# A new order of the work of one attention batch on TensorE, ScalarE and VectorE

**Trace summary.** How to read it: one execution, slowest core, us unless ns; L and a number is a source line. 1 busy time by engine, 2 the same in 40 slices (tenths; PEclk the granted TensorE clock), 3 DMA queues, 4 the chain that set the end, 5 groups by cost and what they waited for, 6 DMA issues and landing times. The chain is left out here.

```text
span 1870.4 us, 37591 instructions
## 1 busy us (share of the span) xinstructions
PE 1678.5 (90%) x14684; PEld 1357.0 (73%) x14684; DVE 1192.7 (64%) x2834; ACT 950.6 (51%) x1586; POOL 511.2 (27%) x507
## 2 busy tenths in 40 slices
PE   5999999987999898797999999976889999999966
PEld 3777777775887556696777777765768777888755
DVE  6777777745777753587666666655656666666646
ACT  3555555552444543352666666643345665655542
POOL 2111111103445740353111111102442233331013
PEclk9999999987999898899999999986989999999979
DMA  4111111006221020332111111002100010000012
GB/s 144 38 39 39 39 39 39 2 1 186 81 77 32 18 84 1 111 103 62 48 49 49 49 49 49 2 24 87 47 34 34 35 35 34 34 2 2 2 48 79
DMA packets 48103, 89.92 MB, mean 48 GB/s; under 512 B 15713, under 2 KB 36241, under 8 KB 44601
## 3 DMA queue, kind: packets, MB, share of 16 engines
q1 hardware_dynamic: 45736, 80.81, 13.6%
q0 software_dynamic: 2192, 6.72, 1.3%
HBM read 87.04 MB, written 0.48 MB: 47 GB/s over the span
## 5 line engine op out<-in xcount | busy, mean ns | idle before, releaser
L1093 ACT ACTIVATE area<-P 125x448 f32<-125x448 f32 x384 | 204.0, 544 | 261.5 <-PE P L620 261.4
L231 POOL TENSOR_TENSOR C<-area,C 128x750 fp32r<-128x750 f32 x96 | 171.8, 1800 | 532.7 <-ACT C L1037 532.7
L531 PE MATMUL P<-C,ws 128*128 128x500 f32 x864 | 207.4, 395 | 16.9 <-POOL C L231 12.8
L531 PEld LDWEIGHTS P<-C,ws 128*128 128x128 f32 x864 | 160.9, 190 | 55.8 <-issue 20.3
L642 PE MATMUL P<-area,v 125*32 125x112 f32 x4608 | 183.6, 271 | 4.5 <-ACT area L1093 4.5
L1528 DVE COPY area<-P 125x448 f32<-125x448 f32 x192 | 119.1, 621 | 95.7 <-PE P L620 95.7
L598 PE MATMUL P<-K,Qm 32*112 32x500 f32 x1728 | 163.1, 426 | 2.9 <-POOL Qm L249 2.7
L531 PE MATMUL P<-wds,act_b 128*128 128x256 f32 (+1 forms) x876 | 124.3, 294 | 35.0 <-DVE act_b L1714 34.4
L642 PEld LDWEIGHTS P<-area,v 125*32 125x32 f32 x4608 | 102.5, 111 | 72.3 <-issue 45.9
L531 PE MATMUL P<-ws,C 128*125 128x256 f32 x1152 | 149.4, 285 | 3.0 <-DVE flags L1383 1.8
L531 PEld LDWEIGHTS P<-wds,act_b 128*128 128x128 f32 (+1 forms) x876 | 118.9, 199 | 43.9 <-DVE act_b L1714 41.2
(11 more groups left out here) (280 smaller groups left out, 3236.1 us busy)
## 6 DMA issues: line engine op xcount, KB each, us to landing
area<-in_ctxT SPq DMA_DIRECT2D x24, 1500.0 KB, 6.6
wu<-in_up SPq DMA_DIRECT2D x37, 256.0 KB, 2.6
wu<-in_up SPq DMA_DIRECT2D x36, 192.0 KB, 2.8
maskf<-in_mask SPq DMA_DIRECT2D x16, 328.1 KB
wd<-in_down SPq DMA_DIRECT2D x37, 128.0 KB, 2.6
wd<-in_down SPq DMA_DIRECT2D x36, 96.0 KB, 2.5
win<-in_wo SPq DMA_DIRECT2D x1, 2048.0 KB, 11.9
pb<-prT SPq DMA_DIRECT2D x8, 224.0 KB, 3.3
```

The lines of the kernel that those rows point to most:

```text
L231: nc.gpsimd.tensor_tensor(C[:, 1, o, c0:c0 + NCTX // 2], ctxT[:, o, c0:c0 + NCTX // 2], C[:, 0, o, c0:c0 + NCTX // 2].bitcast(F32), ALU.su ...
L531: ins = nc.tensor.matmul(out, w(wi, k), x(xi, k), start=first and j == 0, stop=last and j == 2)
L1093: nc.scalar.activation(PT[0:CT, p % 2, g, 0:4 * PR], P[TURN[g]][0:CT, 0:4 * PR], ACT.Copy).then_inc(sem("pt_act"), 1)
```

**Old kernel.**

| | before |
| --- | --- |
| median of 3 runs | 1870.11 us |
| profiled execution, its own time | 1872.42 us |
| span of its trace | 1870.4 us |
| TensorE matmuls busy | 1678.5 us (90%) |
| VectorE busy | 1192.7 us (64%) |
| ScalarE busy | 950.6 us (51%) |
| GpSimd busy | 511.2 us (27%) |
| TensorE busy in 250 to 300 us (layer 0, steady) | 48.32 of 50 us, granted clock 1.00 |
| TensorE busy in 1500 to 1550 us (layer 3, steady) | 49.21 of 50 us, granted clock 1.00 |
| ScalarE exponential of a pair (line 1084), 112 x 1500 | mean 1548 ns |
| ScalarE copy of a turned bank (line 1093), 125 x 448 | mean 544 ns |
| VectorE copy of a turned bank (line 1528), 125 x 448 | mean 621 ns |

**Computes.**

```python
# per batch: x (56, 256), ctx (1500, 256), 16 heads of 16
q = proj_q(norm(x)).reshape(56, 16, 16)
src = relu(ctx @ W_fc + b_fc) if layer == 3 else ctx
k = (src @ W_k).reshape(1500, 16, 16)
v = (src @ W_v).reshape(1500, 16, 16)
s = einsum("qhd,khd->hqk", q, k) / 4 + mask
o = einsum("hqk,khd->qhd", softmax(s), v)
x = x + tanh(g_xattn[layer]) * out_proj(o)      # then the mixture of experts
```

**Change tried.** Only the order of instructions within a batch, the PSUM banks of some groups, and the waits that follow from them change; no arithmetic does.

- TensorE: each score round stands apart from the turn that used to follow it; the six key groups, which ran as one block after four turns, are spread between the turns; the value matmuls of a pair, which were cut into banks 0 and banks 1 and 2, run as one run of 12, and often two pairs one after the other; `heads_to_rows` comes after all value groups (in layer 3, between the third and the fourth support group of the batch after next).
- ScalarE and VectorE follow that order: copies of turned banks, exponentials, key copies, and score copies, which are cut into pieces of one to three pairs between the copies of turned banks. The leads of the next context are made at the end of a batch.
- Key, value and support groups each have a list of banks of their own in place of the common one.

```diff
@@ -197,7 +197,9 @@
         ATT = {0: 0, 2: 1, 3: 2}
         QBANK = {0: (6, 7), 2: (6, 7), 3: (6, 3)}
         TURN = (4, 6, 7)
-        STEADY = (4, 6, 7, 0, 1, 2)
+        KBANK = (4, 6, 0, 3, 2, 6)
+        VBANK = (4, 7, 4, 2, 1, 3)
+        FBANK = (0, 4, 2, 0, 4, 6)
         HALVES = tuple((i % 2, NCTX // 2 * (i // 2)) for i in range(4))
         GROUPS = tuple((g % 2, g // 2) for g in range(6))
         RINGS = len(S)
@@ -588,8 +590,8 @@
                     if o == 1 and c == 0:
                         pe.wait_ge(sem("v_ready"), 6 * bg + 6)
                         if l == 3 and B + 1 < NB:
-                            pe.wait_ge(sem("sup_hi"), 6 * (B + 2))
-                            pe.wait_ge(sem("sup_mid"), 6 * (B + 2))
+                            pe.wait_ge(sem("sup_hi"), 6 * (B + 1) + 4)
+                            pe.wait_ge(sem("sup_mid"), 6 * (B + 1) + 4)
                     for i, (qi, ki) in enumerate(((0, 0), (0, 1), (1, 0))):
                         for j in range(4):
                             r = slice(32 * j, 32 * j + 32)
@@ -607,43 +609,37 @@
                     for g in range(NCH):
                         if n > 0:
                             bank_waits(TURN[g], n, None)
-                        if p == 0 and g == 0:
-                            pe.wait_ge(sem("v_ready"), 6 * (8 * a + B) + 6)
-                            if l == 3 and B + 1 < NB:
-                                pe.wait_ge(sem("sup_hi"), 6 * (B + 1) + (3 if B else 6))
-                                pe.wait_ge(sem("sup_mid"), 6 * (B + 1) + (3 if B else 6))
-                        if p == 4 and g == 0 and B + 1 < NB:
-                            pe.wait_ge(sem("k_hi"), 6 * (8 * a + B + 1) + 3)
-                            pe.wait_ge(sem("k_lo"), 6 * (8 * a + B + 1) + 3)
+                        if p == 0 and g < 2 and l == 3 and B + 1 < NB:
+                            pe.wait_ge(sem("sup_hi"), 6 * (B + 1) + (5 + g if B else 6))
+                            pe.wait_ge(sem("sup_mid"), 6 * (B + 1) + (5 + g if B else 6))
+                        keys_taken = {(2, 0): 1, (4, 1): 2, (5, 1): 6}.get((p, g))
+                        if keys_taken and B + 1 < NB:
+                            pe.wait_ge(sem("k_hi"), 6 * (8 * a + B + 1) + keys_taken)
+                            pe.wait_ge(sem("k_lo"), 6 * (8 * a + B + 1) + keys_taken)
                         for j in range(4):
                             c0 = CT * (4 * g + j)
                             last = nc.tensor.transpose(P[TURN[g]][0:CT, PR * j:PR * j + PR],
                                                        S[n % RINGS][0:PR, c0:c0 + CT], ident[0:PR, 0:PR])
                         last.then_inc(sem("t_done"), 1)
 
-                def values(B, p, groups):
+                def values(B, p):
 
                     bg = 8 * a + B
                     n = 8 * bg + p
-                    if p == 0 and 0 in groups:
+                    if p == 0:
                         pe.wait_ge(sem("v_ready"), 6 * bg + 6)
                         if bg > 0:
                             pe.wait_ge(sem("o_taken"), bg)
-                    if p == 4 and 0 in groups:
+                    if p == 4:
                         pe.wait_ge(sem("oT_sb"), 2 * bg + 1)
-                    if 0 in groups:
-                        pe.wait_ge(sem("pt_act"), 2 * n + 1)
-                    if 1 in groups:
-                        pe.wait_ge(sem("pt_dve"), n + 1)
-                    if 2 in groups:
-                        pe.wait_ge(sem("pt_act"), 2 * n + 2)
-                    for j in range(4 * groups[0], min(NCT, 4 * groups[-1] + 4)):
+                    pe.wait_ge(sem("pt_act"), 2 * n + 2)
+                    pe.wait_ge(sem("pt_dve"), n + 1)
+                    for j in range(NCT):
                         r, c0 = 32 * ((p + j) % 4), 128 * (j % 4)
                         last = nc.tensor.matmul(P[5][r:r + 32, c0:c0 + PR], v[0:CT, j, 32 * p:32 * p + 32],
                                                 PT[0:CT, p % 2, j // 4, PR * (j % 4):PR * (j % 4) + PR],
                                                 start=j < 4, stop=j >= NCT - 4)
-                    if 2 in groups:
-                        last.then_inc(sem("pv_done"), 1)
+                    last.then_inc(sem("pv_done"), 1)
 
                 def heads_to_rows(B):
 
@@ -659,56 +655,80 @@
 
                 def keys_steady(B, g):
 
-                    bank_waits(STEADY[g], 8 * (8 * a + B - 1) + 4, rounds_before(8 * a + B - 1, 1, 2))
-                    key_group(B, g, STEADY[g])
+                    turned = {0: 2, 1: 4, 5: 5}.get(g, 0)
+                    bank_waits(KBANK[g], 8 * (8 * a + B - 1) + turned, rounds_before(8 * a + B - 1, 1, 2))
+                    key_group(B, g, KBANK[g])
 
                 def values_steady(B, j):
-                    bank_waits(STEADY[j], 8 * (8 * a + B), rounds_before(8 * a + B, 0, 2))
-                    value_group(B, j, STEADY[j])
+
+                    if j == 2:
+                        pe.wait_ge(sem("v_ready"), 6 * (8 * a + B) + 1)
+                    else:
+                        bank_waits(VBANK[j], 8 * (8 * a + B), rounds_before(8 * a + B, 0, 2))
+                    value_group(B, j, VBANK[j])
 
                 def support_steady(B, g):
-                    pe.wait_ge(sem("v_ready"), 6 * (8 * a + B - 1) + g + 1)
-                    support_group(B, g, STEADY[g])
+
+                    if g == 0:
+                        bank_waits(FBANK[g], None, rounds_before(8 * a + B - 1, 0, 2))
+                    elif g < 3:
+                        pe.wait_ge(sem("v_ready"), 6 * (8 * a + B - 1) + (3, 4)[g - 1])
+                    elif g < 5:
+                        pe.wait_ge(sem("sup_hi"), 6 * B + g - 2)
+                        pe.wait_ge(sem("sup_mid"), 6 * B + g - 2)
+                    else:
+                        bank_waits(FBANK[g], 8 * (8 * a + B - 1), None)
+                    support_group(B, g, FBANK[g])
 
                 def batch(B):
 
                     more = B + 1 < NB
-                    for p in range(4):
-                        if p >= 2:
-                            score_round(B, 1, p - 2)
-                        if p:
-                            values(B, p - 1, (0,))
-                        turn(B, p)
-                        if p:
-                            values(B, p - 1, (1, 2))
+                    ahead = l == 3 and B + 2 < NB
+                    score_round(B, 1, 0)
+                    turn(B, 0)
+                    turn(B, 1)
+                    if more:
+                        keys_steady(B + 1, 0)
+                    score_round(B, 1, 1)
+                    values(B, 0)
+                    values(B, 1)
+                    turn(B, 2)
+                    turn(B, 3)
                     score_round(B, 1, 2)
                     if more:
-                        keys_steady(B + 1, 0)
-                    values(B, 3, (0, 1, 2))
-                    if more:
-                        for g in range(1, 6):
-                            keys_steady(B + 1, g)
-                    for p in range(4, 8):
-                        if more and p >= 6:
-                            score_round(B + 1, 0, p - 6)
-                        if p > 4:
-                            values(B, p - 1, (0,))
-                        turn(B, p)
-                        if p > 4:
-                            values(B, p - 1, (1, 2))
+                        keys_steady(B + 1, 1)
+                        keys_steady(B + 1, 2)
+                    values(B, 2)
+                    if more:
+                        keys_steady(B + 1, 3)
+                    turn(B, 4)
+                    if more:
+                        keys_steady(B + 1, 4)
+                        keys_steady(B + 1, 5)
+                    values(B, 3)
+                    if more:
+                        score_round(B + 1, 0, 0)
+                    values(B, 4)
+                    turn(B, 5)
+                    turn(B, 6)
+                    values(B, 5)
+                    if more:
+                        score_round(B + 1, 0, 1)
+                    turn(B, 7)
+                    if more:
+                        values_steady(B + 1, 0)
+                    values(B, 6)
+                    values(B, 7)
                     if more:
                         score_round(B + 1, 0, 2)
-                        values_steady(B + 1, 0)
-                    values(B, 7, (0, 1, 2))
-                    if more:
-                        for j in range(1, 4):
+                        for j in range(1, 6):
                             values_steady(B + 1, j)
+                    if ahead:
+                        for g in range(3):
+                            support_steady(B + 2, g)
                     heads_to_rows(B)
-                    if more:
-                        for j in range(4, 6):
-                            values_steady(B + 1, j)
```

(182 more changed lines are left out.)

**Forecast.** The prediction took TensorE to bound the kernel where the change acts: savings of 34, about 30 and about 20 us (ceiling about 84), less about 37 given back, leave 47 net, so 1823 us, range 1798 to 1864.

**After the run.** The changed kernel takes 1797.17 us (median of 4 runs, 1788.96 to 1801.78); the kernel before, in runs on the same chip, 1869.07 us (1865.52 to 1877.55).

What follows compares the result with a forecast made beforehand.

Steps and rivals of the forecast that it cites:

- later rounds of a half: TensorE's second and third score rounds per half contain unlisted waits; spreading rounds out saves about 30 us.
- The listed waits: At the turns, 17.4 us waiting for last value copies and 16.6 for the previous turn's PSUM copy: 34 us removed.
- Value matmuls in one run: One run of 24 instead of cuts into 8 and 16 saves 0.14 us, six times a batch, about 20 us.
- what was to be given back: New waits made by the new order in the attention batches, together about 37 us of loss.
- half a microsecond a batch: Loss at the next batch's first score round, waiting for the sixth key group's ScalarE copy and VectorE rest.
- The other microsecond a batch: Loss from ScalarE's 1.55 us exponential between a turn's two copies, needed soon by value runs, and similar tight places.
- The ceiling of 84 us: Most the change could save in the attention batches, before new waits: about 84 us.
- the forecast gain of 47: Net saving predicted for the whole kernel after new waits are taken off: 47 us.

**Why the prediction was right in direction and too small.**

The main cause: TensorE was held by the two engines that empty PSUM, VectorE and ScalarE, for the most part inside runs that the profile counts as busy, and the new order puts work between the points at which they meet. With VectorE's score copies halved and nothing moved, the batch of layer 0 fell from 46.43 to 45.12 us; with ScalarE's exponential moved behind its two copies and nothing else, the batch of layer 2 fell from 46.40 to 45.10.

- **VectorE paced the score rounds.** That later rounds of a half were waits and not matmul time was forecast, at 30 us, and it is shown: with only the score copies cut to 250 of 500 columns and nothing moved, the six rounds fell from 6.50 to 5.22 us and the batch by 1.31 us in layer 0 and 1.17 in layer 2. In the changed kernel the rounds take 5.22 us too, and the busy time of all score matmuls fell by 25 us (163.1 to 138.1). With the rounds moved apart, and VectorE's score copies, column means and mask in step, the kernel took 1823.85 us against about 1867.
- **The listed waits cost more than their idle column.** The forecast took 34 us from that column, the idle time that the profile lists ahead of a run, and put what lies beyond it at nothing. Moving the turned heads alone, to cover a listed wait of 0.88 us, shortened the batch by 1.1 us in layers 0 and 2 (1848.68 us). Putting ScalarE's exponential behind both copies of a turn, against two listed waits of 0.39 us, gave 1.3 us in layers 2 and 3 (1844.16 us). A turn broken by the wait is 2.14 us from its start to the value matmuls, a whole one 1.49 or 1.50, so that 0.39 us listed stand for 0.65. The Trainium skill, "TensorE: Matmul & The Clock Gate", section "Step-by-step: what each phase is for", says that the drain of one matmul overlaps the fill of the next and that an isolated one cannot hide it; the 0.26 us beside the listed 0.39 agree with that in kind, and no run here measures a drain by itself.
- **Value matmuls in one run.** Forecast at about 20 us, since a pair's 24 rows in one run take less than cut into 8 and 16; in the changed kernel their time fell by 1.0 us a batch (6.49 to 5.49). But the term was taken as additive, and alone it is worth nothing: with the runs in one piece in the old order the kernel took 1869.96 us, since in layer 0 the score rounds grew by 0.53 us a batch where the values shrank by 0.51. That it counts once VectorE no longer sets the pace is inferred from the two kernels; no run cut the values again in the new order.
- **The step that failed is what was to be given back: 37 us.** The forecast took this from the 84 us of savings, for new waits that the new order would make, and came to 47. Of the 37 us, half a microsecond a batch was for the first score round of the next batch, which must wait for the last key group's copies. It came, and larger: 0.72 us in layer 0 and 0.88 in the others, 17.4 us in all. The other microsecond a batch, for ScalarE's exponential between the two copies of a turn and similar tight places, did not: no steady batch lists a wait of a turn for ScalarE, and the 3.3 us of it in all stand in the first or last batch of a layer. As the order reads, it still has an exponential between two copies, but a key group and a score round (together 2.4 us, from 193.57 to 196.00 us) now stand between the turns and the value matmuls that need the second copy; no run takes them out again.
- **The ceiling of 84 us was also low in one place.** Turns shrank by about 1 us a batch beyond their listed waits (12.34 to 11.38 in layer 0), and were not in the sum. The two turns no longer broken are 0.52 of it; with the 0.25 us in the value groups of layers 0 and 2 that went with the wait ahead of a turn, the price of listed waits beyond their column is about 14 us over 21 batches. The rest of what the turns lost stands where a key group follows a turn (1.23 us from the start of the one to the start of the other, in place of 1.49); about as much, 0.36 us, the key groups grew now that they run in pieces.

An estimate from these figures: 17.4 us given back in place of 37 make 20 us, and the price of the waits beyond their column 14; less 5 us at the rounds (25 in place of 30) and the 3.3 us of the listed waits that stayed, that is about the 25 us between the forecast gain of 47 and the measured 72. The first and last batches of the layers, of which no such account was made, lie beside it.

Do the causes make up the whole? In layer 2, singly measured: 1.17 (score copies halved), 1.10 (heads last) and 1.30 us (exponentials behind both copies), 3.57 of the 3.81 us by which the batch shrank. In layer 0 they are 1.31, 1.08 and 0.66, 3.05 of 4.02; the value runs' 1.0 us and the new wait of 0.72 lie beside them. In layer 3 no run halved the score copies. This adding up is a check of size, not a law, since savings were seen to cancel: rounds apart, value runs in one piece and heads last gave 47 us together, not the 59 that they gave singly (43 + 19 - 3), and the loss is in layer 0. With the score copies halved in layers 0 and 2 and the exponential out of the way besides, these three came to 1804.79 us, 16 of the 24 us that were left to the changed kernel. In layer 3, with whole copies, that kernel's batch stayed 0.96 us above the changed one's, and two turns a batch, waiting for VectorE's copy, cost 0.9 us there. So by size VectorE and ScalarE explain most of the last 24 us as well. But these runs made the engines lighter, which the changed kernel does not; that it gains the same by standing key groups between turns is read from its order. 0.3 us a batch in layer 2 and 0.8 in layer 0, by which the turns of that kernel are above eight times 1.49 us, were not taken apart further.

That fewer changes of kind (of TensorE from one kind of matmul to another) made the time by themselves is not borne out: with the rounds apart, two cuts of the values less a batch were worth 0.24 of the 2.02 us by which layer 0's batch shrank; with four cuts less and nothing else, the time stayed.

**What to carry to other kernels.**

An engine that is 90% busy may still be the one that waits: compare the same run of instructions where it is free and where it is not (a score round of 0.93 against one of 1.46 us), and look at what the engine that empties its PSUM banks does from one meeting to the next (VectorE came to the next round's first copy after 3.38 us, TensorE began that round after 3.21). Where another engine sets the pace of a stretch, a saving on the busy engine can turn into a longer wait; first spread the meetings out or lighten the pacing engine, then count the savings. And test a pace by lightening the suspected engine with nothing moved; that separates it from theories about the busy engine's own order.

**What the runs showed that was not expected.**

- A saving can vanish without a trace in the idle columns: with the value matmuls in one run and nothing else changed, 0.51 us less in them, 0.53 us more in the score rounds, batch 46.43 to 46.44 us.
- A listed wait within a run of transposes cost 0.65 us where the column says 0.39, and one ahead of a turn 1.1 where it says 0.88.
- Half the columns do not halve a copy: VectorE's score copies of 250 columns take 0.41 to 0.42 us, those of 500 take 0.67 to 0.68.
